# Cross-attention of a decoder layer: values taken one tile late with columns of ones, the mask added on TensorE, the maximum taken and subtracted by VectorE straight from PSUM

### What does this kernel compute?

```python
x = _layernorm(x + attn(x, Wq, Wk, Wv))              # 16 heads of 16
...
Q, K, V = heads(x @ Wq + bq), heads(ctx @ Wk + bk), heads(ctx @ Wv + bv)
energy = einsum('bhqd,bhkd->bhqk', Q, K) * scale      # 77 keys, scale 1/4
energy = where(mask == 0, -1e9, energy)
out = einsum('bhqk,bhkd->bhqd', softmax(energy), V)
x = _layernorm(x + out @ Wo + bo)
...
logits = x @ Wg + bg                                  # 8 experts, top 2
sel = (relu(x @ W1[e] + b1[e]) @ W2[e] + b2[e]) of the two best e
x = gamma * norm(sum(sel * softmax(top logits)) + x) + beta
```

### Which lines change?

The mask becomes a bf16 tile of 0 or -2^100, which TensorE adds to the scores by a product with the identity before the score products accumulate on it. VectorE takes the maximum from PSUM and subtracts it while writing the scores to SBUF; GpSimd's two passes over the scores go. The probabilities are turned undivided. The value matrix has one more column for each head with ones at the head's rows, so that each product also yields the sum; the values are computed for each tile one tile late, scaled by VectorE from PSUM, turned on TensorE and copied by ScalarE. The value product lies in bank 5, through which one chunk of the turned probabilities also passes. The output projection of a group moves to the second tile of the next group, the turn of x2 to the fourth, the ranks of the first half to tile 13, and the low halves of the routed rows go from VectorE to GpSimd. Cut to its core:

```diff
-MASKED = -4.0e9
-NO_CAP = 3.0e38
+MASKED = -2.0 ** 100
...
-        vbd = sb("vbd", [P, B, 2, VC, P])
+        vbd = sb("vbd", [P, B, 2, VC, HALF * OW])
+        vone = sb("vone", [P, VC, HALF])
...
+        shade = sb("shade", [P, NT, SC], BF16)
...
 
         START2 = (2, 3, 5)
 
-        LOGITS = [bank[i][:, c:c + 4 * NE] for i, c in ((6, 0), (6, 0), (2, 0), (3, 0))]
+        LOGITS = [bank[i][:, c:c + 4 * NE] for i, c in ((5, FREE), (5, FREE), (2, 0), (3, 0))]
         RANKS = [bank[3][:, c:c + (HT + 1) * NE].rearrange("p (n e) -> p n e", e=NE) for c in (FREE, 128)]
         Y_BANK = (6, 7)
-        SCORED = (9, 13)
-        X2_BANK = (6, 6, 0)
+        X2_BANK = (6, 6, 2)
+        O2 = bank[5][:, 0:2 * HALF * OW]
...
+                    for e in range(4):
+                        pe.matmul(bank[e][:, 0:4 * SC], ident16[:, :], shade[:, n:n + 1, :].to_broadcast([P, 4, SC]), start=True, stop=False, skip_group_check=True)
                 for e in range(4):
                     rows_ = slice(2 * HD * e, 2 * HD * e + 2 * HD)
                     mm = pe.matmul(bank[e][:, 2 * SC * half:2 * SC * half + 2 * SC], q2T[rows_, half, i * P:i * P + P],
                                    kbd[rows_, g // 2, half, 2 * e:2 * e + 2, :].rearrange("p h s -> p (h s)"),
-                                   start=True, stop=True, skip_group_check=True)
+                                   start=False, stop=True, skip_group_check=True)
                 if half == 1:
                     mm.then_inc(s2_ready, 1)
 
             def turn_probs(n, between):
 
-                if n < NT - 2:
-                    pe.wait_ge(p2_done, n + 1)
-                else:
-                    pe.wait_ge(last_divided, n - NT + 3)
+                pe.wait_ge(p2_exp, n + 1)
                 for j, chunks in enumerate(TURNS):
-                    m = 3 * n + j
-                    if m >= 2:
-                        pe.wait_ge(pT_done, m - 1)
+                    if j == 0 and n:
+                        pe.wait_ge(pT_done, 3 * n)
+                        pe.wait_ge(o2T_done, max(n - 2, 0))
+                    elif j == 1 and n:
+                        pe.wait_ge(o2_scaled, n - 1)
+                        pe.wait_ge(logits_taken, max(0, min((n - 5) // 4, 2)))
+                    elif j == 2:
+                        pe.wait_ge(pT_done, 3 * n + 1)
+                        if n >= 2:
+                            turn_o2(n - 2, 2 * P)
                     for k, (half, c) in enumerate(chunks):
                         flat = sc2[:, n % SR, half * HALF:(half + 1) * HALF, :].rearrange("p h s -> p (h s)")
-                        tr = pe.transpose(bank[4 + m % 2][0:VROWS[c], k * P:k * P + P], flat[:, c * P:c * P + VROWS[c]], ident[:, :])
+                        tr = pe.transpose(bank[4 + j % 2][0:VROWS[c], k * P:k * P + P], flat[:, c * P:c * P + VROWS[c]], ident[:, :])
                     tr.then_inc(p2_turned, 1)
                     if j:
                         between(j - 1)
-                    elif n + FAR in SCORED:
-                        logits2(SCORED.index(n + FAR))
...
+            def values2(n):
+
+                b = n // 4 // 2
+                pe.wait_ge(pT_done, min(3 * n + 5, 3 * NT))
+                if n:
+                    pe.wait_ge(o2_scaled, n)
+                for half in range(2):
+                    for c in range(VC):
+                        lo, hi = (0, HALF) if c == 0 else V_HEADS[c]
+                        mm = pe.matmul(O2[:, (half * HALF + lo) * OW:(half * HALF + hi) * OW], pT[0:VROWS[c], half, c, n % PT * P:n % PT * P + P],
+                                       vbd[0:VROWS[c], b, half, c, lo * OW:hi * OW], start=(c == 0), stop=(c == VC - 1), skip_group_check=True)
+                mm.then_inc(o2_ready, 1)
+
+            def turn_o2(n, at):
+
+                pe.wait_ge(o2_scaled, n + 1)
+                for half in range(2):
+                    tr = pe.transpose(bank[4][:, at + half * P:at + half * P + P], o2n[:, n % ON, half * P:half * P + P], ident[:, :])
+                tr.then_inc(o2_turned, 1)
 
...
@@ -804,41 +816,38 @@
 
                 if i == 1 and g < TG - 1:
                     turn_probs(n, lambda k: [project_q2(g + 1, half) for half in range(2)] if k == 0 else None)
+                    values2(n - 1)
                     for half in range(2):
                         next_scores(half)
-                elif i == 3 and g < TG - 1:
-                    turn_probs(n, lambda k: None)
                 else:
                     turn_probs(n, next_scores)
+                    if i == 0 and g > 1:
+                        pe.wait_ge(pT_done, 3 * n + 2)
+                        logits2(g - 2)
+                    if n:
+                        values2(n - 1)
                 if i == 0 and g < TG - 1:
                     turn_x1(g + 1)
-                if i == 1 and 0 < g < TG - 1:
+                if i == 1 and g:
+                    project_o2(g - 1)
+                if n == NT - 3:
+                    rank(0)
+                    rank(1)
+                if i == 3 and g:
                     turn_x2(g - 1)
-                if i == 3 and g < TG - 1:
-                    values2(g, 0)
-                    if n == NT - 5:
-                        pe.wait_ge(s2_taken, NT - 2)
-                        rank(0)
-                        rank(1)
-                        values2(g, 1)
-                        next_scores(0)
-                    else:
-                        next_scores(0)
-                        values2(g, 1)
-                    next_scores(1)
-                    project_o2(g)
-                elif n in (NT - 3, NT - 1):
-                    for half in range(2):
-                        values2(g, half, slice((i - 1) * P, (i + 1) * P))
-            turn_x2(TG - 2)
+            values2(NT - 1)
+            pe.wait_ge(o2T_done, NT - 2)
+            turn_o2(NT - 2, 0)
             logits2(TG - 2)
+            pe.wait_ge(o2T_done, NT - 1)
...
-            def take(n, between=None):
-
+            def take(n):
+
+                raw = quad[:, :, 0:4 * SC].rearrange("p e (h s) -> p e h s", s=SC)
+                most = max2[:, n % SR, :].rearrange("p (e h) -> p e h", e=4)
                 dve.wait_ge(s2_ready, n + 1)
+                dve.tensor_reduce(most, raw, AX_X, ALU.max).then_inc(s2_max, 1)
+                dve.wait_ge(s2_max, n + 1)
                 if n >= SR:
                     dve.wait_ge(p2_turned, 3 * (n - SR) + 3)
-                dve.tensor_tensor(sc2[:, n % SR, :, :].rearrange("p (e h) s -> p e h s", e=4),
-                                  quad[:, :, 0:4 * SC].rearrange("p e (h s) -> p e h s", s=SC),
-                                  cap[:, n:n + 1, :].rearrange("p o (u s) -> p o u s", u=1).to_broadcast([P, 4, 4, SC]),
-                                  ALU.min).then_inc(s2_taken, 1)
-                if between is not None:
-                    between()
-                dve.wait_ge(s2_taken, n + 1)
-                dve.tensor_reduce(max2[:, n % SR, :], sc2[:, n % SR, :, :], AX_X, ALU.max).then_inc(s2_max, 1)
-
...
+            def scale2(n):
+
+                out = O2.rearrange("p (a h d) -> p a h d", a=2, d=OW)
+                inv = inv2[:, n % 2, :].rearrange("p (a h) -> p a h", a=2)
+                dve.wait_ge(o2_ready, n + 1)
+                dve.reciprocal(inv, out[:, :, :, HD]).then_inc(o2_recip, 1)
+                dve.wait_ge(o2_recip, n + 1)
+                if n >= ON:
+                    dve.wait_ge(o2_turned, n - ON + 1)
+                dve.tensor_tensor(o2n[:, n % ON, :].rearrange("p (a h d) -> p a h d", a=2, d=HD), out[:, :, :, 0:HD],
+                                  inv.rearrange("p a (h o) -> p a h o", o=1).to_broadcast([P, 2, HALF, HD]), ALU.mult).then_inc(o2_scaled, 1)
 
...
-                    if 0 < g < TG - 1:
-                        norm_x2(g - 1)
-                    sum_probs(n + 1)
-                    if g == TG - 1:
-                        last_divide(n + 1)
-                    sum_probs(n + 2)
-                    if g == TG - 1:
-                        last_divide(n + 2)
-                elif i == 3 and g < TG - 1 or i == 0 and 0 < g < TG - 1:
-                    sum_probs(n + 1)
-                    if n == NT - 5:
-                        sum_probs(n + 2)
-                if i == 0 and g:
+                    scale2(n - 1)
+                if n + FAR < NT:
+                    take(n + FAR)
+                if i != 1 and n:
+                    scale2(n - 1)
+                if i == 0 and g > 1:
+                    top_two(g - 2)
+                if i == 2 and g:
                     bn = residual2(g - 1)
                     link(bn)
                     start_moments(4 * g - 4, 4 * g)
                 if n == 3:
                     root_moments(KT, NT)
                     norm_x1(2)
-                if i == 3 and g == 1:
-                    norm_x1(3)
-                if n == NT - 5:
+                elif i == 3:
```

(124 more changed lines are left out.)

72 lines of the change are left out of this document (14 added, 58 removed).

### What does the profiler show before the change?

How to read it: one execution, slowest core, us unless ns; L and a number is a source line. 1 busy time by engine, 2 the same in 40 slices (tenths; PEclk the granted TensorE clock), 3 DMA queues, 4 the chain that set the end, 5 groups by cost and what they waited for, 6 DMA issues and landing times.

```text
span 847.9 us, 14878 instructions
## 1 busy us (share of the span) xinstructions
PE 711.4 (84%) x4760; PEld 331.3 (39%) x4760; DVE 638.0 (75%) x1087; ACT 487.9 (58%) x982; POOL 305.9 (36%) x249
## 2 busy tenths in 40 slices
PE   6789999999999999998998878876768998789800
PEld 3442222223222222222222245454557776566600
DVE  2488888877878888786885689999918655589765
ACT  2225677777777767775777653533336666456621
POOL 8100600000000299791002456647722574444321
PEclk9898999999999999998999897887769999899965
DMA  7756040030400689885000073000141333412121
GB/s 197 182 119 157 8 94 20 19 75 19 95 20 20 155 235 279 265 249 144 1 1 1 1 271 126 1 1 1 57 144 44 95 125 94 140 51 93 59 100 49
DMA packets 51171, 80.75 MB, mean 95 GB/s; under 512 B 16468, under 2 KB 35415, under 8 KB 49689
## 3 DMA queue, kind: packets, MB, share of 16 engines
q1 hardware_dynamic: 37065, 44.91, 19.4%
q0 software_dynamic: 9952, 31.29, 12.1%
q10 hardware_dynamic: 4080, 3.61, 1.8%
HBM read 48.21 MB, written 33.11 MB: 96 GB/s over the span
## 4 chain that ended last, share of the span: by engine, by line
PE 54%; DVE 23%; DMA 7%; issue 6%; POOL 4%; ACT 4%; SPq 1%; DVEq 1%; ACTq 0%; POOLq 0%
PE bank L544 12%; PE bank L536 12%; PE quad L517 11%; DVE rowmax L959 5%; PE quad L868 5%; PE bank L885 5%; DMA kstack<-k_parts 3%; PE bank L468 3%; DVE hl L1189 2%; ACT probs L1495 2%; POOL x_sorted L1785 2%; DVE sc L1062 1%; DVE max L1069 1%; DMA qstack<-q_parts 1%; DVE sum L1074 1%
## 5 line engine op out<-in xcount | busy, mean ns | idle before, releaser
L959 DVE TENSOR_REDUCE rowmax<-quad 128x1 f32<-128x1024 f32 x256 | 303.0, 1219 | 77.9 <-PE quad L517 77.3
L1495 ACT ACTIVATE probs<-bank 128x512 f32<-128x512 f32 x512 | 284.1, 595 | 117.4 <-PE bank L536 114.8
L536 PE MATMUL bank<-qstack,kstack 98*128 98x512 bf16 x512 | 195.9, 391 | 12.6 <-ACT probs L1495 10.9
L517 PE MATMUL quad<-kstack,qstack 96*128 96x512 bf16 x512 | 178.4, 389 | 16.3 <-DVE rowmax L959 6.7
L544 PE MATMUL bank<-probs,v_all 128*32 128x512 f32 x1024 | 140.0, 615 | 0.0
L868 PE MATMUL quad<-xbT,w 128*128 128x128 bf16 x1104 | 119.9, 225 | 22.7 <-DVE hl L1189 16.3
L536 PEld LDWEIGHTS bank<-qstack,kstack 98*128 98x128 bf16 x512 | 49.1, 97 | 194.6 <-ACT probs L1495 164.8
L868 PEld LDWEIGHTS quad<-xbT,w 128*128 x1104 | 91.3, 100 | 53.8 <-issue 39.0
L1619 ACT ACTIVATE hid<-quad,b 128x128 f32<-128x128 f32 x184 | 52.5, 369 | 60.1 <-PE quad L868 59.2
L517 PEld LDWEIGHTS quad<-kstack,qstack 96*128 96x128 bf16 x512 | 48.6, 99 | 78.1 <-DVE rowmax L959 39.2
L1839 POOL DMA_INDIRECT y_tokens<-ysb,dest x46 | 47.3, 1029 | 83.1 <-DVE ysb L1203 75.3
(11 more groups left out here) (184 smaller groups left out, 946.1 us busy)
## 6 DMA issues: line engine op xcount, KB each, us to landing
xb<-x_sorted SPq DMA_DIRECT2D x46, 129.0 KB, 2.4
x_sorted<-blank POOLq DMA_DIRECT2D x6, 774.0 KB, 9.2
w1raw<-in_w POOLq DMA_DIRECT2D x8, 512.0 KB, 6.1
w2raw<-in_w POOLq DMA_DIRECT2D x8, 512.0 KB, 6.5
w_split<-w1two POOLq DMA_DIRECT2D x8, 512.0 KB, 5.6
w_split<-w2two POOLq DMA_DIRECT2D x8, 512.0 KB, 4.2
w<-w_split SPq DMA_DIRECT2D x16, 256.0 KB, 5.7
w<-w_split SPq DMA_DIRECT2D x4, 1024.0 KB, 11.4
```

The costliest lines, as they stand in the source:

```text
L517: mm = pe.matmul(bank[2 * (p % 2) + e], q, kstack[slot][0:MAXROW, j, e * 512:e * 512 + 512], start=True, stop=True)
L536: mm = pe.matmul(bank[4 + i % 2], kstack[slot][0:KROWS, j, kt * P:kt * P + P], qstack[slot][0:KROWS, half, j, :], start=True, stop=True)
L959: dve.tensor_reduce(rowmax[:, k % 2, p:p + 1], quad[:, 2 * (p % 2):2 * (p % 2) + 2, :].rearrange("p a n -> p (a n)"), AX_X, ALU.max).then_ ...
L1495: act.activation(probs[:, i % PR, :], bank[4 + i % 2], ACT.Exp, scale=INV4).then_inc(probs_ready, 1)
```

### How long did it take before?

| | us |
|---|---|
| median of three runs | 849.8 (845.98 to 850.09) |
| the profiled execution's own time | 849.72 |
| its span | 847.9 |
| TensorE busy | 711.4 |
| VectorE busy | 638.0 |
| ScalarE busy | 487.9 |
| GpSimd busy | 305.9 |
| mean granted clock of TensorE | 0.921 |

### What did the forecast say?

VectorE was taken to bound cross-attention before, the order of waits after. Scatters 13 us late, less perhaps 4 us from the feed-forward stage, gave 9 us more, tempered to 7: 857 us, between 838 and 870.

### Faster or slower?

Change in run time: +1.9%.

| | before | after |
|---|---|---|
| median, us | 847.4 (845.98 to 850.09, 10 runs) | 865.54 (857.04 to 874.89, 10 runs) |
| profiled execution, its own time, us | 849.72 | 863.35 |
| its span, us | 847.9 | 861.5 |
| TensorE busy, us | 711.4 | 735.1 |
| VectorE busy, us | 638.0 | 591.8 |

The changed kernel is slower: the ratio is 1.0189, with a 95% interval of 1.0157 to 1.022. The profiled spans differ by 13.6 us and the medians by 18.1 us. The changed kernel's median counts two executions in a slower state (873.51 and 874.89 us) that the ratio leaves out; by the ratio the loss is 16 us.

A forecast was written before the change was run, and what follows sets the result against it.

The forecast's parts named there:

- the order of waits: Cross-attention: neither VectorE nor TensorE alone is over 37 us a group, so tight waits between scores decide, giving 38 us.
- VectorE's need: Cross-attention: with sums and low halves removed and scaling added, VectorE would need about 29 us a group of four tiles.
- A group was forecast at 38 us: Cross-attention: steps between scores of about 12, 12.5, 7 and 6.6 us, against 36.9 before; less in the first group.
- The term for TensorE's added work: Cross-attention: mask products, small value products and turns of the outputs add an estimated 4 to 5 us a group.
- The wait ahead of the turn of x2: Last tile of a group: TensorE idles some 6 us behind VectorE's steps and four normalisations of 755 ns.
- The marks at the end of the stage: End of cross-attention: ranks near 609 us, first scatter near 613.5, last of sixteen starting near 632.5.
- The forecast's 13 us: End of cross-attention: the last scatter starts near 632.5 us, 13 us late, against 619.82 before.
- The place of the ranks: End of cross-attention: ranks move from tile 11 to 13, behind an output projection, delaying the scatters; last 13 us late.
- the gain in the feed-forward stage: Feed-forward stage: gives back perhaps 4 us, as VectorE no longer computes eight low halves there.
- the tempering from 9 to 7 us: Whole kernel: the summed loss of 9 us was lowered to 7 for the forecast.
- The strongest way to the other side: Cross-attention: TensorE idles less, clock rises from 0.85, a group takes 31 us, time 842 us; chance of faster 0.28.

### Why was the prediction right, and which of its steps missed?

The main cause of the outcome is that TensorE took over from VectorE as the engine that sets the pace of cross-attention, with more work and with waits that add to it, and that its heaviest new load is the value products. Along the chain of releases through the stage, VectorE went from about 70 to 31 us and TensorE from 18 to 69. The value products went from 19.4 to 42.6 us busy, as the turned probabilities with 128 columns became their weights, twice as many are needed, and the weight loads rose from 5.2 to 41.3 us. With eight of the ten value products of a tile left out the changed kernel took 853.9 us instead of 865.5, and the ratio to the kernel before fell from 1.0189 to 1.0093. With the turns of x2 moved to where their input is ready as well, it took 850.1 us, ratio 1.0035: of the 1.89 per cent (16 us) lost, 1.54 (13 us) were given back. The Trainium skill ("TensorE: Matmul & The Clock Gate", LDWEIGHTS) says that a weight load's time follows the number of its columns; the trace agrees in direction and not in proportion, with 133 ns for 32 columns and 208 ns for 128 in the mean.

The forecast was 857 us, slower by 7, and the measured 865.5 us is slower by 18.1 (16 by the ratio). The direction was right, and the time lies in the stated range of 838 to 870 us because that range is wide; the loss that was forecast is less than half of the one that came. Point by point:

- The prediction said that VectorE, which bounded the stage, would be relieved and that the order of waits would give the gain back. That held in the main. VectorE's work between the marks (the first turn of probabilities and the first expert block) fell from 120.0 to 79.7 us, and it now waits 27.5 us for scores. VectorE's need was put at 29 us a group of four tiles; it was 22.4 in one of 43.2 us, where its normalisations, among others, took 407 ns instead of the 755 of before. TensorE, said to stay under 37 us, was busy for 37.3 in that group.
- A group was forecast at 38 us where it had taken 36.9. From the turns of the probabilities of tile 5 to those of tile 9 it took 42.9 us (522.07 to 564.98), and from tile 9 to tile 13 it took 37.7 (to 602.72). The forecast held for one of the two, and the other had the long stretch at the low clock.
- The term for TensorE's added work was mis-sized. It was put at 4 to 5 us a group. The value products alone brought 5.8 (23.2 us over four groups), the mask products and the turns of the outputs another 4.5. Net of older work that ran at a higher clock it was 6.4 us a group, 25.5 us in all. The value products were called small, with no price of their own; what counts in them is the weight load.
- The wait ahead of the turn of x2 was forecast at 6 us and measured at 5.06 and 3.75. Behind the first TensorE ran for 14 us at a mean granted clock of 0.62, behind the second for 3.5 us at 0.50. No step of the prediction had that. With those waits taken away the clock fell to 0.63 over 18 us all the same in the third group, and the time fell by 5 us, within the uncertainty.
- The marks at the end of the stage look better met than they were. Ranks at 611.0 us (609 forecast), first scatter at 614.5 (613.5) and blocks 14.3 us late (13) are times of a profile whose cross-attention began 3.5 us sooner. That was luck as far as the forecast goes: it began 3.9 us sooner in the kernel before with only the ranks moved, too. Counted from the first turn of probabilities, the ranks came after 124.0 us and not 118.5, and the blocks 17.9 us late. The forecast's 13 us also took the fifteenth scatter of the kernel before (619.82 us) for the last; from the sixteenth (621.08) its own 632.5 would have been 11.4 us late.
- The place of the ranks was given too much weight. The same move to tile 13 in the kernel before cost 0.51%, 4.7 us, and its expert blocks began 3.5 us later after the first turn of probabilities. There the ranks came after 108.0 us, in the changed kernel after 124.0: with the ranks in the same place, what stands ahead of them takes 16 us longer. Taken ahead of tile 13's products in the changed kernel, the ranks gained nothing measurable, since GpSimd's scatters then stood 6.37 us for another group's inverse root.
- The step that missed outright is the gain in the feed-forward stage. It was to give back 4 us, as VectorE computes eight low halves fewer there; from the first expert block to the end both kernels take 221 to 222 us. Those eight took 421 ns each there, not the 1198 they take in cross-attention, and VectorE's work in the stage fell by 2.5 us with hardly an effect on its length. Without that term, and without the tempering from 9 to 7 us, the forecast would have been 13 us slower.
- The strongest way to the other side, a higher granted clock and a group in 31 us, came in one half: the mean clock of the stage rose from 0.80 to 0.87, but the work grew by more.

Leaving out the mask products altogether brought nothing that can be measured (862.5 us, ratio 1.0205, interval 1.0137 to 1.0272), at a mean granted clock of the stage of 0.81 where it had been 0.87. So 10 us of TensorE's added work cost no visible time, and 21 us of value products cost 8. Why the one counts and not the other is not settled; the clock is one possibility, and it wasn't tried apart. About 3 us of the loss remain with the value products cut and the turns moved. They would fit the later ranks, as that stage takes 140.96 us and the one of the kernel before with the ranks moved 139.11, but the sum of the parts was not measured in one kernel.

### What carries over to other kernels?

When work is moved off the engine that sets the pace, price it on the engine that receives it by its weight loads and not by the columns streamed alone. Here twenty passes with 128 new weight columns each, for 34 to 136 streamed ones, took 2.44 us at the full clock, and the weight loads were busy for 41.3 of the 42.6 us of all such passes. Ask too whether the products given up ran side by side, as the old ones with 32 weight columns did. Time on that engine is not paid one for one, as part of what is saved turns into waits for the other engines: 21 us of its work gave back 8 here, and 13 only when a dependent step was also moved behind its input.

### What did the runs show of the hardware that was not expected?

TensorE's granted clock moved with its load: the stage ran at 0.80 before, at 0.87 with 25 us more work, and at 0.81 with the mask products left out, in the same 153 us as with them. Over the whole kernel all four executions without the mask products had 0.914 to 0.927, and of twelve with them ten had 0.926 to 0.939 and two 0.921. Why is open. A stretch at 0.62 came behind an idle time of 5.06 us, and one at 0.63, in the run with the turns of x2 moved, behind waits of 0.83 and 1.40 us only. The Trainium skill ("TensorE: Matmul & The Clock Gate", HAM oscillation) describes waits that bring the lower clock, which then slows the work behind them; the first stretch agrees, and the second shows that much shorter waits can stand ahead of one.

VectorE's normalisation of 128x256 values in SBUF took 725 ns in the mean in this stage while GpSimd ran its passes of 2.25 us beside it, and 407 ns with those gone, an instruction that the change doesn't touch. In the kernel before, the subtraction that makes the low halves took 1198 ns in the mean there and 421 ns among the expert blocks, where those passes don't run. The Trainium skill ("SBUF — State Buffer", Who interferes with whom) names a pair of SBUF ports that the two engines share and hold exclusively, which would do this. No run here takes only the GpSimd passes away, so that it is the ports is argued and not shown.
